# Two global maxima in one hop each, y rounded in halves, and GpSimd's work around them placed elsewhere

**Trace summary.** The page is one execution under the profiler, slowest core; times in us unless marked ns, Lnnn a source line. Parts: engine busy times, 40 slices in busy tenths (PEclk is TensorE's granted clock), DMA queues, the critical chain, the costliest instruction groups (busy, mean ns, idle before and its releaser), DMA issues.

```text
span 248.7 us, 3882 instructions
## 1 busy us (share of the span) xinstructions
PE 199.0 (80%) x1348; PEld 117.6 (47%) x1348; DVE 179.5 (72%) x327; ACT 149.8 (60%) x232; POOL 152.6 (61%) x268
## 2 busy tenths in 40 slices
PE   5989997969999978496699877993979893678750
PEld 2646664435454544122276633441346771566440
DVE  1588886986768767888954698739389768559763
ACT  3678779996768606285800226758968785793200
POOL 6239658380000499901609035998997998878885
PEclk9999999999999999889569999998899998599996
DMA  6899400000000000000000000000000000000011
GB/s 208 317 377 390 150 1 1 3 3 0 3 0 3 3 0 0 0 0 0 4 0 0 0 3 0 1 0 3 0 3 0 0 3 11 10 24 20 25 42 42
DMA packets 6676, 10.25 MB, mean 41 GB/s; under 512 B 640, under 2 KB 5504, under 8 KB 6528
## 3 DMA queue, kind: packets, MB, share of 16 engines
q1 hardware_dynamic: 6656, 9.99, 11.5%
HBM read 8.94 MB, written 1.05 MB: 40 GB/s over the span
## 4 chain that ended last, share of the span: by engine, by line
POOL 30%; PE 28%; DVE 21%; issue 9%; ACT 7%; DMA 3%; SPq 1%; POOLq 0%; ACTq 0%; DVEq 0%
POOL ne L559 9%; PE banks L1334 5%; PE banks L1471 4%; POOL rs L434 3%; PE banks L1366 3%; PE banks L1286 3%; DVE gmax L1037 3%; DMA xs<-in_x 3%; PE banks L1318 3%; POOL nt L561 3%; POOL xb L529 2%; POOL xb L534 2%; POOL late L580 2%; DVE s L892 2%; POOL late L585 2%
## 5 line engine op out<-in xcount | busy, mean ns | idle before, releaser
L783 ACT ACTIVATE early<-vaug,nt 128x1024 bf16<-128x1024 f32 x40 | 45.8, 1144 | 16.0 <-POOL nt L561 9.0
L1255 PE MATMUL banks<-ident_h 128*128 128x512 f16 x150 | 37.6, 392 | 2.7 <-DVE ident_h L822 2.7
L681 ACT ACTIVATE probs<-banks,nbound 128x1024 f32<-128x1024 f32 x32 | 34.2, 1121 | 8.7 <-PE banks L1318 8.3
L1604 PE MATMUL banks<-wfin,probs 128*128 128x256 f32 x96 | 23.7, 403 | 4.6 <-ACT probs L791 4.6
L559 POOL TENSOR_SCALAR ne<-signs,na,nb 128x1 f32<-128x1 f32 x32 | 23.4, 731 | 1.6 <-ACT early L783 1.5
L1255 PEld LDWEIGHTS banks<-ident_h 128*128 128x128 f16 x150 | 14.5, 102 | 18.1 <-DVE ident_h L822 2.7
L1604 PEld LDWEIGHTS banks<-wfin,probs 128*128 128x128 f32 x96 | 19.0, 203 | 7.8 <-issue 3.8
L1334 PE MATMUL banks<-probs,vaug 128*32 128x256 f32 x256 | 17.1, 385 | 0.2 <-ACT probs L681 0.2
L1286 PE MATMUL banks<-wqkv,xnT 128*128 128x512 f32 x32 | 15.5, 606 | 0.9 <-ACT xnT L647 0.9
L1144 DVE SCALAR_TENSOR_TENSOR w1s<-vaug,tpos 128x1024 f32<-128x1024 f32 x8 | 10.2, 1279 | 7.2 <-POOL tpos L566 7.2
L1187 DVE SCALAR_TENSOR_TENSOR probs<-vaug,thresh 128x1024 f32<-128x1024 f32 x8 | 11.6, 1484 | 4.2 <-DVE flag L1164 2.6
(11 more groups left out here) (217 smaller groups left out, 494.1 us busy)
## 6 DMA issues: line engine op xcount, KB each, us to landing
row<-in_rows SPq DMA_DIRECT2D x1, 1536.0 KB, 10.6
xs<-in_x SPq DMA_DIRECT2D x4, 256.0 KB, 6.3
w1s<-in_w SPq DMA_DIRECT2D x1, 1024.0 KB, 12.9
w2s<-in_w SPq DMA_DIRECT2D x1, 1024.0 KB, 9.7
wsyn<-in_wsyn_t SPq DMA_DIRECT2D x1, 1024.0 KB, 11.3
wfin<-in_wout_t SPq DMA_DIRECT2D x1, 1024.0 KB, 13.7
out_x<-late SPq DMA_DIRECT2D x8, 128.0 KB, 1.7
wqkv<-in_w_qkv SPq DMA_DIRECT2D x1, 768.0 KB, 5.5
```

The lines of the kernel that those rows point to most:

```text
L681: nc.scalar.activation(probs[:, u % 4, :], pairs[u % 2][:, :], ACT.Exp, bias=nbound[:, 0:1], scale=DH ** -0.5 / QK_SCALE ** 2).then_inc(ex ...
L783: nc.scalar.activation(junk[len(counts) % 2], zp[:, t % 4, :], ACT.Sign, bias=nt[:, t, i:i + 1], accum_out=signs[:, t, i:i + 1]).then_inc( ...
L1255: nc.tensor.matmul(bank(bk), ident_h[:, :], ident_h[:, :].unsqueeze(1).broadcast_to([P, 4, P]), start=True, stop=True)
L1604: ins = nc.tensor.matmul(bank(6 + t % 2)[:, 0:D], hT[:, t % 2, P * f:P * f + P], tfin[:, f, :], start=(f == 0), stop=(f == FT - 1))
```

**Old kernel.**

| | us |
|---|---|
| median of 3 runs (lowest to highest) | 252.14 (250.01 to 252.72) |
| profiled execution, its own time | 250.58 |
| its span in the profile | 248.7 |
| in it: 1/scale of y known | 97.14 |
| first product of the first linear | 103.11 |
| last maximum of h done | 115.67 |
| 1/scale of h known | 117.43 |
| last rounding of h done | 126.27 |
| key direction on VectorE | 126.56 to 127.46 |
| last product of the second linear done | 131.90 |
| GpSimd at the synapse bias | 89.82 to 102.93 |
| busy: PE, DVE, ACT, POOL | 199.0, 179.5, 149.8, 152.6 |

**Reference program.**

```python
def _quant_per_tensor(x):
    scale = jnp.maximum(jnp.max(jnp.abs(x)) / QMAX, EPS)
    q = jnp.clip(jnp.round(x / scale), -QMAX, QMAX).astype(jnp.int8)
    return (q, scale)
def _dyn_quant_linear(x, w, b):
    qx, sx = _quant_per_tensor(x)
    qw, sw = _quant_per_channel(w)
    acc = jnp.matmul(qx.astype(jnp.int32), qw.T.astype(jnp.int32))
    return acc.astype(jnp.float32) * (sx * sw) + b
h = _dyn_quant_linear(hidden_state, w1, b1)      # hidden_state is y below
h = jax.nn.gelu(h, approximate=False)
return _dyn_quant_linear(h, w2, b2)
...
z = x_flat @ ternary_quant(W_syn).T + b_syn      # b_syn: the synapse bias
```

**Patch.** Each maximum takes one trip to TensorE: one product with the column spread over 128 columns and the identity leaves, in every partition, the row of all maxima, and VectorE takes the largest in each. The column maximum of y is issued ahead of the last copy of y. The rounding of y goes in two halves of 512 tokens, and the first linear waits by halves for its first tile. Tiles 2 and 6 of h go to VectorE, and the product of tile 4 to ScalarE. GpSimd's split of the synapse bias waits for the rounding of y; `lnbo` and `wq` come before it. The key direction moves from behind the rounding of h into the hop of h, and the warm-up passes there are 6 before the hop and 7 behind it (before: 6 behind it).

```diff
@@ -386,9 +382,8 @@
         stored = [sem("stored0"), sem("stored1")]
 
         N_CONST = 5
-        POOL_F = (2, 6)
         F2_LATE = 5
-        ACT_F = (1, 3, 5, 7)
+        ACT_F = (1, 3, 4, 5, 7)
         steps = {"pool": 0, "dve": 0}
 
         def chain(eng, which, s, ins):
...
@@ -493,22 +488,17 @@
 
             pool.wait_ge(syn_inv, 1)
             step(pool.tensor_scalar(bs, r("b_syn"), ssyn_inv[:, 0:1], 1.0, ALU.mult, ALU.mult))
-            for j in range(3):
+            step(pool.tensor_tensor(lnbo, r("ln_beta"), r("b_out"), ALU.add))
+            pool.tensor_tensor(wq, r("rms_w"), r("query"), ALU.mult).then_inc(lnbo_ready, 1)
+            pool.wait_ge(yq_ready, 5)
+            for j in range(2):
                 step(pool.tensor_scalar(bsyn3[32 * j:32 * j + 32, :], bs[32 * j:32 * j + 32, :], 1.0, 1.0, ALU.mult,
                                         ALU.mult))
-                if j < 2:
-                    step(pool.tensor_scalar(bsb, bs, 1.0, 1.0, ALU.mult, ALU.mult))
-                    step(pool.tensor_tensor(bs, bs, bsb, ALU.subtract))
-
-            pool.tensor_tensor(lnbo, r("ln_beta"), r("b_out"), ALU.add).then_inc(bsyn_ready, 1)
+                step(pool.tensor_scalar(bsb, bs, 1.0, 1.0, ALU.mult, ALU.mult))
+                step(pool.tensor_tensor(bs, bs, bsb, ALU.subtract))
+            pool.tensor_scalar(bsyn3[64:96, :], bs[64:96, :], 1.0, 1.0, ALU.mult, ALU.mult).then_inc(bsyn_ready, 1)
             pool.wait_ge(bsyn_ready, 1)
-            pool.tensor_tensor(wq, r("rms_w"), r("query"), ALU.mult).then_inc(lnbo_ready, 1)
-
-
-            pool.wait_ge(sx_ready, 2)
-            for f in POOL_F:
-                step(pool.tensor_scalar(hid[:, f, :], hid[:, f, :], sx_inv[:, 1:2], ROUND, ALU.mult, ALU.add))
-                pool.tensor_scalar(hq[:, f, :], hid[:, f, :], 1.0, -ROUND, ALU.mult, ALU.add).then_inc(hq_pool, 1)
+
 
             def residual(t):
                 pool.wait_ge(f2_scaled, t + 1)
...
@@ -730,11 +720,14 @@
             act.wait_ge(act_step, 2)
             load_table(ACT.Gelu)
             act.wait_ge(sx_ready, 1)
-            nc.scalar.activation(tmp[:, :], yT[:, 1, :], ACT.Identity, bias=round_col[:, 0:1],
-                                 scale=sx_inv[:, 0:1]).then_inc(y_scaled, 1)
+            for n in range(2):
+                nc.scalar.activation(tmp[:, 512 * n:512 * n + 512], yT[:, 1, 512 * n:512 * n + 512], ACT.Identity,
+                                     bias=round_col[:, 0:1], scale=sx_inv[:, 0:1]).then_inc(y_scaled, 1)
             act.wait_ge(ld_col, 16)
             for f in range(FT):
                 act.wait_ge(f1_ready, f + 1)
+                if f == 0:
+                    act.wait_ge(yq_ready, 3)
                 nc.scalar.activation(hid[:, f, :], pairs[f % 2][:, :], ACT.Gelu,
                                      bias=col[:, COLS["b1"][0] + f:COLS["b1"][0] + f + 1],
                                      scale=sc1[:, f:f + 1]).then_inc(gelu_done, 1)
...
@@ -959,9 +952,22 @@
 
             def move_y(b):
                 dve.wait_ge(y_ready, b + 1)
-                dve.tensor_reduce(ymax[:, b:b + 1], bank(7), AX.X, ALU.max, apply_absolute_value=True)
+                ins = dve.tensor_reduce(ymax[:, b:b + 1], bank(7), AX.X, ALU.max, apply_absolute_value=True)
+                if b == B - 1:
+                    step(ins)
+                    column_max(ymax[:, :], 0)
                 dve.tensor_copy(yT[:, :, S * b:S * b + S],
                                 bank(7).rearrange("p (m n) -> p m n", m=KD)).then_inc(y_moved, 1)
+
+            def column_max(src, n):
+                dve.tensor_reduce(amax[:, n:n + 1], src, AX.X, ALU.max).then_inc(am_col, 1)
+
+            def scale_from(n):
+
+                dve.wait_ge(am_all, n + 1)
+                step(dve.tensor_reduce(sx[:, n:n + 1], bank(4 - 4 * n)[:, 0:P], AX.X, ALU.max))
+                step(dve.tensor_scalar(sx[:, n:n + 1], sx[:, n:n + 1], 1.0 / QMAX, 1e-8, ALU.mult, ALU.max))
+                return dve.reciprocal(sx_inv[:, n:n + 1], sx[:, n:n + 1])
 
             def move_wT(i):
                 dve.wait_ge(wT_ready, i + 1)
...
@@ -1012,37 +1018,35 @@
                 if b == 1:
                     ternary_scales()
 
-            def scale_from(src, n):
-
-                dve.tensor_reduce(amax[:, n:n + 1], src, AX.X, ALU.max).then_inc(am_col, 1)
-                dve.wait_ge(am_row, n + 1)
-                dve.tensor_reduce(amax1[0:1, n:n + 1], bank(4 - 4 * n)[0:1, 0:P], AX.X, ALU.max).then_inc(am_one, 1)
-                dve.wait_ge(am_all, n + 1)
-                step(dve.tensor_scalar(sx[:, n:n + 1], bank(4 - 4 * n)[:, P:P + 1], 1.0 / QMAX, 1e-8, ALU.mult, ALU.max))
-                return dve.reciprocal(sx_inv[:, n:n + 1], sx[:, n:n + 1])
-
             dve.wait_ge(y_moved, B)
-            scale_from(ymax[:, :], 0).then_inc(sx_ready, 1)
+            scale_from(0).then_inc(sx_ready, 1)
             dve.wait_ge(sx_ready, 1)
-            step(dve.tensor_scalar(yT[:, 0, :], yT[:, 0, :], sx_inv[:, 0:1], ROUND, ALU.mult, ALU.add))
-            dve.tensor_scalar(yq[:, 0, :], yT[:, 0, :], -ROUND, None, ALU.add).then_inc(yq_ready, 1)
-            dve.wait_ge(y_scaled, 1)
-            dve.tensor_scalar(yq[:, 1, :], tmp[:, :], -ROUND, None, ALU.add).then_inc(yq_ready, 1)
-            dve.tensor_scalar(sc1[:, :], s1[:, :], sx[:, 0:1], None, ALU.mult).then_inc(yq_ready, 1)
+            for n in range(2):
+                half = slice(512 * n, 512 * n + 512)
+                step(dve.tensor_scalar(yT[:, 0, half], yT[:, 0, half], sx_inv[:, 0:1], ROUND, ALU.mult, ALU.add))
+                dve.tensor_scalar(yq[:, 0, half], yT[:, 0, half], -ROUND, None, ALU.add).then_inc(yq_ready, 1)
+                dve.wait_ge(y_scaled, n + 1)
+                dve.tensor_scalar(yq[:, 1, half], tmp[:, half], -ROUND, None, ALU.add).then_inc(yq_ready, 1)
+                if n == 0:
+                    dve.tensor_scalar(sc1[:, :], s1[:, :], sx[:, 0:1], None, ALU.mult).then_inc(yq_ready, 1)
             dve.wait_ge(s2row_ready, 1)
             dve.tensor_copy(s2row[:, :], bank(5)[:, 0:D]).then_inc(s2row_moved, 1)
+            dve.wait_ge(lnbo_ready, 1)
+            dve.wait_ge(ld_wk, 16)
             ternary(wsyn, tsyn, 0, slice(HID, 2 * HID))
             for f in range(FT):
                 dve.wait_ge(gelu_done, f + 1)
                 ins = dve.tensor_reduce(gmax[:, f:f + 1], hid[:, f, :], AX.X, ALU.max, apply_absolute_value=True)
             step(ins)
-            scale_from(gmax[:, :], 1).then_inc(sx_ready, 1)
+            column_max(gmax[:, :], 1)
+            for k in range(KD):
+                step(dve.scalar_tensor_tensor(out=key_dir_junk, in0=wk[:, k, :], scalar=1.0, in1=wq, op0=ALU.mult,
+                                              op1=ALU.mult, accum_out=key_dir[:, k:k + 1]))
+            scale_from(1).then_inc(sx_ready, 1)
             dve.wait_ge(sx_ready, 2)
             dve.wait_ge(s2row_moved, 1)
             scaled = 0
             for f in range(FT):
-                if f in POOL_F:
-                    continue
                 if f in ACT_F:
                     scaled += 1
                     dve.wait_ge(h_scaled, scaled)
...
@@ -1053,11 +1057,6 @@
                                                ALU.add))
                     dve.tensor_scalar(hq[:, f, cols_], hid[:, f, cols_], -ROUND, None, ALU.add).then_inc(hq_dve, 1)
             step(dve.tensor_scalar(scale2[:, :], s2row[:, :], sx[:, 1:2], None, ALU.mult))
-            dve.wait_ge(lnbo_ready, 1)
-            dve.wait_ge(ld_wk, 16)
-            for k in range(KD):
-                step(dve.scalar_tensor_tensor(out=key_dir_junk, in0=wk[:, k, :], scalar=1.0, in1=wq, op0=ALU.mult,
-                                              op1=ALU.mult, accum_out=key_dir[:, k:k + 1]))
             for t in range(T):
                 dve.wait_ge(f2_ready, t // TPB + 1)
                 dve.tensor_tensor(xr[:, t, :], bank(4 + t // TPB)[:, D * (t % TPB):D * (t % TPB) + D], scale2[:, :],
...
@@ -1428,11 +1427,8 @@
             ins.then_inc(s2row_ready, 1)
 
             def spread_max(n):
-                bk = bank(4 - 4 * n)
                 pe.wait_ge(am_col, n + 1)
-                nc.tensor.transpose(bk[0:1, 0:P], amax[:, n:n + 1], ident[:, :]).then_inc(am_row, 1)
-                pe.wait_ge(am_one, n + 1)
-                nc.tensor.matmul(bk[:, P:P + 1], ones[0:1, :], amax1[0:1, n:n + 1], start=True,
+                nc.tensor.matmul(bank(4 - 4 * n)[:, 0:P], amax[:, n:n + 1].broadcast_to([P, P]), ident[:, :], start=True,
                                  stop=True).then_inc(am_all, 1)
 
             keep_warm(3, 0)
...
@@ -1440,11 +1436,12 @@
             keep_warm(10, 0)
             pe.wait_ge(wT_moved, B - 1)
             pe.wait_ge(wT_last, 1)
-            pe.wait_ge(yq_ready, 3)
             for f in range(FT):
                 if f >= 2:
                     pe.wait_ge(gelu_done, f - 1)
                 for n in range(2):
+                    if f == 0:
```

(19 more changed lines are left out.)

**Predicted.** The prediction saw one serial chain through two global maxima, bound at y's scale by VectorE's rounding. Gains of 5 us at y and 3 at h gave 252.1 - 5 - 3 = 244.0 us, range 240.5 to 247.5.

**Effect.** Faster: a run takes 3.2% less time than it did.

The changed kernel takes 243.34 us in the median of 4 runs (242.35 to 244.44), against 252.43 us for the kernel before, measured beside it (250.01 to 253.30). The ratio is 0.9681, 95% interval 0.9624 to 0.9739: 3.2% faster, or 8.1 us. The profiled execution took 244.44 us, with a span of 242.6 us.

The account below looks back on a forecast made before the run.

Parts of the forecast that it names:

- GpSimd stretches the rounding of y: After y's scale: VectorE steps of 1.4, 2.6 and 1.0 us are long because GpSimd's bias chain runs beside them.
- The bias split would stretch the maxima of h in its new place: At h's eight maxima: 0.9 us more each, 7 us back, 254 us with a slow clock; slower by over 1% 0.05.
- The halves of y: Rounding of y: three steps for each of two halves take 2.2 to 2.6 us, against 6.0 before the first product.
- the clock of the first products: First linear: with TensorE loaded through the gap, the clock of 0.57 is not expected to come back.
- the y term: From y's scale through the first linear: it ends 4.5 to 5.5 us earlier, taken as 5.
- The hops: One-hop maxima: some 0.4 us gained at y; the same at h, but the 0.9 us key direction there leaves no gain.
- The rounding of h without GpSimd: At h: rounding on VectorE takes 7.3 us against 8.8; scale to last product 10 to 13 instead of 14.5, 3 off.
- the last 24 products: End of the second linear: 4.8 us at clock 0.50, about half at full clock; the clock is the uncertain half.

**Why the prediction was right.**

The main cause of the 8.1 us is GpSimd in VectorE's way. With only that changed in the kernel before (the bias split behind the rounding of y, the two tiles of h from GpSimd to VectorE, and one product from VectorE to ScalarE) it took 243.11 us; the whole change took 243.34, and the kernel before 252.43. Counted from the product that completes y to the last product of the second linear, that alone gives 7.82 of 8.64 us; 0.46 us of the gain was lost further on. The one product on ScalarE was not tested by itself.

**GpSimd stretches the rounding of y: right, and shown.** The prediction read VectorE's steps of 1.4, 2.6 and 1.0 us, beside GpSimd's bias split, as waits on GpSimd. With the split alone moved behind them they took 0.70, 0.69 and 0.23 us, and the last maximum of h came 4.42 us earlier. With all of the change but the moved split it came 1.5 us later than before the change. In that run a step on 128 x 8 values began 0.12 us after a GpSimd subtraction and ended 0.03 us after it, in 2.08 instead of 0.22 us. The Trainium skill says this in its page "SBUF — State Buffer", section "Who interferes with whom": VectorE in a two-port mode and GpSimd share a pair of SBUF ports, and whichever issues second waits until the other's whole instruction is done. The trace agrees, with these 2.08 us.

**The bias split would stretch the maxima of h in its new place: it did not.** This was the strongest way for the time to end on the other side. The eight maxima, with the split beside them, took 9.21 us, 1.15 us each, and 1.17 before. Only the ternary step between rounding and maxima suffered: 1.96 us beside GpSimd, and 1.27 us where the split, no longer made to wait for the rounding, had ended 0.9 us earlier. The same section of the skill says that a reduction on this chip never contends, and that an instruction with two inputs in SBUF does with one of GpSimd that reads SBUF. Both agree with these numbers.

**The halves of y: the step that was over-read.** The prediction put three steps for each of two halves at 2.2 to 2.6 us, against 6.0 us before the first product, and took an end of the first linear 5 us earlier from that, from the hop and from the clock of the first products. Both halves took 2.90 us, and the first product did come 1.72 us after the scale, instead of 2.4 us with whole tiles and the split out of the way. But the last maximum of h came 4.67 us earlier, and 4.42 without halves and without the one hop. As the hop gave 0.39 us, the halves cost rather than gained: 14.25 us from the scale to the last maximum, against 14.1 with whole tiles. The reason stands in VectorE's timeline: from the scale of y on it has 0.17 us of idle time up to the last maximum, since rounding, ternary weights and eight maxima of 1.15 us follow each other. An earlier start of TensorE and ScalarE shortens none of that. The clock of the first products rose from 0.57 to 1.00, as forecast, and two waits of VectorE for ScalarE behind them, 0.65 and 0.66 us before, went; what the clock and what the earlier start gave of that was not separated. So the size of the y term was nearly right (5 against 4.67 us), and the halves had no part in it.

**The hops: right.** At y the one hop (one trip to TensorE for the maximum in place of two) gave 0.39 us to the scale (0.4 forecast). At h the key direction, put into the hop, ate that up: 1.71 us, against 1.76.

**The rounding of h without GpSimd: right in kind, 0.9 us short.** Three products and eight roundings were to take 7.3 us instead of 8.8, and took 7.64. From scale to last product 10 to 13 us were forecast, with 3 off; it took 10.55, with 3.92 off. Of these, 1.20 us lie ahead of the last rounding and 2.72 behind it, where TensorE needs 2.91 us instead of 5.63. What was mis-sized is that second part: the prediction's own figures, 1.5 us for the rounding and half of 4.8 us for the last 24 products, come to 3.9 us, but it called the clock uncertain and took 3. It also left out what TensorE waits for. In the kernel before, tile 1 of h was rounded late, and 5.70 us after the scale TensorE had 56 products to do at one go, part of them at a clock of 0.50:

```profile
123.13 8.77 PE L1471 MATMUL banks<-w2qT,early 128*128 128x256 f16 x56 [0.41 <-DVE early L1054]
```

In the changed kernel it keeps up and waits for VectorE's last roundings instead:

```profile
122.56 2.78 PE L1468 MATMUL banks<-w2qT,early 128*128 128x256 f16 x24 [1.09 <-DVE early L1058]
```

With the two tiles put back on GpSimd in the changed kernel the stretch took 13.30 us, and 12.01 with the clock held at 1.00 by 16 extra passes. So of 2.75 us the clock is 1.29, and 1.46 is VectorE's first steps: in both of these kernels the 56 products begin 5.72 us after the scale, when tile 1 is rounded, which the changed kernel has done after 2.44 us.

**The warm-up passes: no part in the result.** With 6 passes behind the hop of h, as before the change, instead of 6 ahead of it and 7 behind, the clock fell to 0.79 from 112 to 120 us, and the stretch took the same 10.55 us, since TensorE still waited 1.09 us for VectorE before the last 24 products. Here a slow clock cost 1.29 us where TensorE had a backlog of 56 products, and nothing where it waited for another engine.

**The term that was missing.** 244 was the sum of 252.1 - 5 - 3. The measured terms are 4.67, 0.05 and 3.92 us gained, and 0.46 us lost behind the last product, for which no run was made and whose cause is open. That 8.18 us came so close to 8 is in part luck: 8.64 us were gained, and the loss took the excess off. The last product to the end of the span took between 116.80 and 117.52 us in the eight profiled kernels; among those with the changed kernel's code there it differs by 0.67 us, so the loss may be no more than that spread.

**What to carry to other kernels.**

If a short VectorE instruction takes several times what its like takes elsewhere, lay GpSimd's timeline beside it: if its end coincides with the end of a GpSimd instruction, move that work to a stretch in which VectorE does reductions, even if GpSimd then finishes later, as long as nothing waits for it (here GpSimd had 11.4 us to spare behind the split). Do not count on smaller steps while the two still collide: each can wait for a GpSimd instruction anew, as five of seven did here. And before you start an engine earlier, look whether the engine that ends the stage has any idle time for that to fill.

**What was not expected of the hardware.**

Beside GpSimd, VectorE's rounding in halves took 7.6 us from the scale on, and whole tiles in the kernel before 5.8 us, both with the step on eight values per partition. How much of that the halves are was not separated, since GpSimd's split also ended 1.2 us later after the scale. The step on eight values waited as the long ones did: 2.08 us instead of 0.22.

The clock fell behind a pause of TensorE of only 1.60 us. With the bias split alone moved, and with GpSimd alone taken out, it was at 0.50 from 112 to 116 us, where the longest idle time of TensorE in the 10 us before was 1.60 us, just ahead of the hop of h; the kernel before, with the same 1.60 us there, still had 0.75 from 116 to 120 us and fell to 0.50 only after it. The changed kernel without the passes ahead of the hop had the same 1.60 us there, and 0.79 from 112 to 120 us. With the passes in that place it stayed at 1.00.
